# A separate order of work for the tail of a two-layer conditioned attention kernel

**Profiler page.** The page is one execution under the profiler, slowest core; times in us unless marked ns, Lnnn a source line. Parts: engine busy times, 40 slices in busy tenths (PEclk is TensorE's granted clock), DMA queues, the critical chain, the costliest instruction groups (busy, mean ns, idle before and its releaser), DMA issues.

```text
span 481.6 us, 6546 instructions
## 1 busy us (share of the span) xinstructions
PE 425.6 (88%) x2122; PEld 256.4 (53%) x2122; DVE 342.4 (71%) x784; ACT 265.2 (55%) x494; POOL 97.3 (20%) x220
## 2 busy tenths in 40 slices
PE   3858989998988999969979999789989996989886
PEld 0623736333354666735537667446455762467665
DVE  5588778677886977756879877847877743187574
ACT  2400567544659566656586757475856676621412
POOL 6982010000025210022062300120432002211000
PEclk9855799999999999988999999979999998889999
DMA  7732400322140014020600040202300000120001
GB/s 224 247 126 87 133 3 1 100 81 90 46 155 2 1 43 138 3 88 1 213 31 2 1 153 27 89 4 93 106 3 1 1 2 2 44 65 1 0 2 44
DMA packets 22330, 29.58 MB, mean 61 GB/s; under 512 B 3404, under 2 KB 12436, under 8 KB 22296
## 3 DMA queue, kind: packets, MB, share of 16 engines
q1 hardware_dynamic: 21030, 28.11, 18.0%
q10 hardware_dynamic: 1074, 1.05, 0.6%
q0 software_dynamic: 192, 0.01, 0.0%
HBM read 9.75 MB, written 2.10 MB: 25 GB/s over the span
## 4 chain that ended last, share of the span: by engine, by line
PE 65%; DVE 17%; ACT 9%; issue 5%; POOL 3%; DMA 1%; DVEq 0%; ACTq 0%
PE w_ps L1111 16%; PE m_ps L1270 13%; PE y_ps L1298 12%; PE s_ps L1282 10%; DVE negmax L1021 5%; PE w_ps L1133 4%; DVE stats_last L756 3%; ACT zn L668 2%; ACT probs L696 2%; PE w_ps L1238 1%; PE w_ps L1230 1%; ACT k_sb L636 1%; ACT x_in L668 1%; PE m_ps L1111 1%; PE w_ps L1223 1%
## 5 line engine op out<-in xcount | busy, mean ns | idle before, releaser
L1021 DVE TENSOR_REDUCE negmax<-m_ps 128x1 f32<-128x512 f32 x256 | 170.3, 684 | 71.0 <-PE m_ps L1270 70.2
L696 ACT ACTIVATE probs<-s_ps 128x512 f32<-128x512 f32 x256 | 147.5, 597 | 117.4 <-PE s_ps L1282 116.6
L1270 PE MATMUL m_ps<-k_stack,q_stack 126*128 126x512 f32 x256 | 124.8, 497 | 13.6 <-DVE negmax L1021 10.1
L1282 PE MATMUL s_ps<-q_stack,k_stack 128*128 128x512 f32 x256 | 105.8, 418 | 3.1 <-ACT probs L696 3.1
L1270 PEld LDWEIGHTS m_ps<-k_stack,q_stack 126*128 126x128 f32 x256 | 51.9, 203 | 89.8 <-DVE negmax L1021 64.6
L1298 PE MATMUL y_ps<-probs,v_aug 128*32 128x512 f32 x512 | 72.3, 632 | 0.0
L1282 PEld LDWEIGHTS s_ps<-q_stack,k_stack 128*128 128x128 f32 x256 | 49.9, 196 | 15.9 <-ACT probs L696 9.3
L466 POOL TENSOR_TENSOR newton_last<-rstd_last 128x4 f32<-128x4 f32 x27 | 5.3, 198 | 244.3 <-DVE rstd_last L772 242.9
L1133 PE MATMUL w_ps<-ident,zn 128*128 128x128 f32 x88 | 20.4, 333 | 13.6 <-ACT zn L668 10.2
L1133 PEld LDWEIGHTS w_ps<-ident,zn 128*128 128x128 f32 x88 | 12.4, 158 | 22.2 <-issue 11.1
L1111 PE MATMUL w_ps<-w_hi,at_hi 128*128 128x256 f32 (+1 forms) x78 | 24.1, 323 | 0.0
(11 more groups left out here) (256 smaller groups left out, 669.2 us busy)
## 6 DMA issues: line engine op xcount, KB each, us to landing
q_stack<-qk_hi SPq DMA_DIRECT2D x32, 128.0 KB
q_stack<-qk_lo SPq DMA_DIRECT2D x32, 128.0 KB
k_stack<-qk_hi SPq DMA_DIRECT2D x32, 128.0 KB
k_stack<-qk_lo SPq DMA_DIRECT2D x32, 128.0 KB
x_res<-in_x SPq DMA_DIRECT2D x4, 512.0 KB, 3.7
out<-x_res SPq DMA_DIRECT2D x4, 512.0 KB, 3.0
x_in<-in_x SPq DMA_DIRECT2D x3, 512.0 KB, 3.9
embw<-in_L_cond_emb_w SPq DMA_DIRECT2D x1, 1024.0 KB, 7.9
```

The source lines that it names most:

```text
L696: act.activation(probs[:, k % 2, j, :], s_ps[j % 2][:, :], ACT.Exp).then_inc(S["exp"], 1)
L1021: dve.tensor_reduce(negmax[:, g % 2, TT * j + t:TT * j + t + 1], m_ps[M_BANK[TT * h + t]][:, :], AX.X, ALU.max, negate=True).then_inc(S["m ...
L1270: pe.matmul(m_ps[M_BANK[TT * h + t]][:, :], qs[g][0:ROWS_SCORE, j, P * t:P * t + P], ks[g][0:ROWS_SCORE, j, :], start=True, stop=True).the ...
L1282: pe.matmul(s_ps[j % 2][:, :], ks[g][0:ROWS_SHIFTED, j, P * c:P * c + P], qs[g][0:ROWS_SHIFTED, j, :], start=True, stop=True).then_inc(S[" ...
```

**Starting point.**

| what | before |
|---|---|
| time, median of 3 runs | 483.17 us (482.64 to 483.42) |
| the profiled execution's own time | 483.36 us |
| its span | 481.6 us |
| TensorE matmuls busy | 425.6 us (88%) |
| VectorE busy | 342.4 us (71%) |
| ScalarE busy | 265.2 us (55%) |
| GpSimd busy | 97.3 us (20%) |
| last attention product of the last sequence | about 420.9 us |
| issue of the last store | 478.27 us |

**Task.**

```python
def layer0(x, emb):                       # 16 heads of 16, mask of ones
    xn = layer_norm(x) * w + b
    q, k, v = xn @ q_w + q_b, xn @ k_w + k_b, xn @ v_w + v_b
    att = softmax(q . k over the keys, per head)
    y = att @ v
    scale, shift = split(silu(emb) @ emb_w + emb_b)
    h = layer_norm(y) * (1 + scale) + shift
    return x + silu(h) @ out_w + out_b

def layer1(x, emb, src_mask):
    xn = layer_norm(x)
    q, k, v = xn @ Wq + bq, xn @ Wk + bk, xn @ Wv + bv
    k = where(src_mask == 1, -inf, k);  v = where(src_mask == 1, 0, v)
    q = softmax(q, over the 16 of a head);  k = softmax(k, over the tokens)
    attn = einsum('bhse,bhsd->bhed', k, v)
    y = einsum('bhtd,bhed->bhte', q, attn)
    h = layer_norm(y) * (1 + scale) + shift
    return x + silu(h) @ film_out_W + film_out_b
```

**Modification.** The tail gets a table of its own, `TAIL`, for all engines. The two halves of `ln_b` and `ln_c` come each behind its half of `out_a` and `y1`. `k1` goes in front of `qv` 0. `k1t` and `attn` go in front of `softmax_q` and `q1t`. Five counts of `BUSY_TAIL` stay, two of them changed (`film_a` 19 to 17, `out_a` 8 to 14), and two go (`k1t`, `q1t`). The last store is issued in two halves. The loops of GpSimd and VectorE change as ScalarE's and TensorE's do and are left out below.

```diff
--- before.py
+++ after.py
@@ -68,7 +68,19 @@
               "ln_a", "ln_b", "ln_c", "ln_next", "z_a", "z_b", "z_c", "z_next", "softmax_q")
 
 WITH_PRODUCT = [piece for k in range(16) for place in PLACES[k] for piece in place if piece[0] not in NO_PRODUCT]
-BUSY_TAIL = {('film_a',0):19,('out_a',0):8,('z1t',0):24,('k1t',1):1,('q1t',0):2,('film_c',0):20,('out_c',0):15}
+BUSY_TAIL = {('film_a', 0): 17, ('out_a', 0): 14, ('z1t', 0): 24, ('film_c', 0): 20, ('out_c', 0): 15}
+TAIL = [
+    ('ye', 3), ('yt', 3), ('ln_a', 0), ('ln_a', 1), ('ls_a', 0),
+    ('z_a', 0), ('z_a', 1), ('film_a', 0), ('film_a', 1), ('hi_a', 0),
+    ('hi_a', 1), ('out_a', 0), ('ln_b', 0), ('out_a', 1), ('ln_b', 1),
+    ('ls_b', 0), ('z_b', 0), ('z_b', 1), ('z1t', 0), ('z1t', 1),
+    ('k1', 0), ('k1', 1), ('qv', 0), ('k1e', 0), ('qv', 1),
+    ('k1e', 1), ('k1n', 0), ('qv', 2), ('qv', 3), ('k1t', 1),
+    ('k1t', 0), ('attn', 0), ('softmax_q', 0), ('q1t', 0), ('q1t', 1),
+    ('y1', 0), ('ln_c', 0), ('y1', 1), ('ln_c', 1), ('ls_c', 0),
+    ('z_c', 0), ('z_c', 1), ('film_c', 0), ('film_c', 1), ('hi_c', 0),
+    ('hi_c', 1), ('out_c', 0), ('out_c', 1),
+]
 W_BANKS = 3
 BANK = {piece: i % W_BANKS for some in (True, False)
         for i, piece in enumerate(piece for piece in WITH_PRODUCT if (piece[0] in PREPARE) == some)}
@@ -298,11 +310,8 @@
                 if bb is not None:
                     yield name, n, bb
 
-        LAST_ONLY = [(name, n) for k in range(H) for place in PLACES[k] for name, n in place
-                     if name not in NEXT + OWN + PREPARE or (name in ("ye", "yt") and n == G - 1)]
-
         TAIL_TURN = {}
-        for piece_of_tail in LAST_ONLY:
+        for piece_of_tail in TAIL:
             if piece_of_tail[0] not in NO_PRODUCT:
                 TAIL_TURN[piece_of_tail] = (len(TAIL_TURN) + 1) % len(BANKS)
 
@@ -443,9 +452,12 @@
 
             def tail(b):
                 load_last(b)
-                store(b)
-
-                sp.wait_ge(S["stored"], at("stored", b + 1, 16))
+                for n in range(2):
+                    sp.wait_ge(S["oc_set"], at("oc_set", b, n + 1))
+                    sp.dma_start(tiles(out[b])[:, 2 * n:2 * n + 2, :], x_res[:, 2 * n:2 * n + 2, :])\
+                       .then_inc(S["stored"], 16)
+
+                sp.wait_ge(S["stored"], at("stored", b + 1, 32))
 
             batches(sp, step, lambda: None, tail)
...
             def tail(b):
-                for name, n in LAST_ONLY:
+                for name, n in TAIL:
                     piece(name, n, b, True)
```

**After the run.** The edit hardly moved the run time (-0.36%).

The changed kernel takes 481.37 us (median of 8 runs, 480.11 to 483.63), the kernel before 483.08 us (median of 8 runs, 482.36 to 483.85). The ratio is 0.9964, 95% interval 0.9949 to 0.9979: faster by 0.36%, or 1.7 us of 483. The prediction said 480.9 us.

What follows compares the result with a forecast made beforehand. The prediction took the tail, behind the last attention, as one chain of short pieces with nothing beside it. Its terms, 0.7 - 0.2 + 0.9 + 0.2 + 0.7 = 2.3 us, gave 480.9 us, range 480.0 to 482.3.

Steps and rivals of the forecast that it cites:

- The store: At the kernel's end: half of the last store goes earlier, so about 0.7 us less of the 3.30 us from issue to end.
- The statistics behind out_a: Layer norm behind out_a: two of four statistics run while TensorE makes the second half; the chain loses 0.7 us.
- k, v and q up to y1, the product with q: From k to y1: k first, k and v's product beside q's exponential; y1 begins near 460.15, 0.9 us earlier.
- the terms that it names, 2.0, 0.9 and 0.6 us: Up to y1: k and v's product from about 456.4 to 458.4, q's turns 0.9 us, 0.6 us of two copies sticking out.
- The statistics behind y1: Layer norm behind y1: statistics only partly hidden, as VectorE does them ahead of the second half; 0.1 to 0.3 us gained, 0.2 summed.
- The step that failed first: Ahead of out_a: six more constant matmuls end near 434.6 at 0.23 us each; out_a starts late, costing 0.2 us.
- The step that failed second: Rest of the tail: the sum holds no term for a falling clock, which appears only as the way to a slower time.
- the way to a slower time: Out_a and the products: fewer constants let the clock fall, about 3.5 us, ending near 484.4; slower by over 0.2%: chance 0.05.
- the terms of the order: Tail order: 0.7 us from statistics behind out_a, 0.9 from k to y1, 0.2 from statistics behind y1.

**Why the prediction was right in sum and wrong in two of its terms.**

The main cause of the measured 1.7 us lies in the tail alone, the last 60 us behind the last eviction of the attention (ScalarE's copy that ends the last sequence's attention): it fell from a mean of 61.47 us in four traces to 60.05 us in two. Three things shorten it and one gives back. The store in halves saves 0.76 us. The new order saves 1.2 us up to the last layer norm. The new counts of constant matmuls keep the fall of the granted clock out of the products of out_a, the output product of layer 0: in three of four old traces the clock fell there and the second sum of out_a came 17.16 to 17.35 us behind the eviction, now it comes at 16.31 to 16.61, about 0.8 us earlier. Against that, the clock now falls behind film_c's turns (the transposes ahead of layer 1's FiLM block), and the 15 constants ahead of out_c (the output product of layer 1), the first 3 us of them at the half clock, cost 1.16 us.

**The store: 0.7 us forecast, 0.76 measured.** From the end of the last sum to the end 3.36 us became 2.60. With the store in halves as the only change it was 2.60 us again, with one transfer in the changed kernel 3.40.

**The statistics behind out_a: 0.7 us forecast, 0.52 measured.** From the second sum's start to the first combination of the statistics it took 2.03 us and takes 1.51. Two statistics cost 0.75 us, a little more than half of four (1.40), and they start 0.72 us behind the sum's start, where the four started 0.60 behind it.

**k, v and q up to y1, the product with q: 0.9 us forecast, 0.64 measured.** From the first scaling of the layer norm to y1 it took 18.66 us and takes 18.02. From the start of k and v's product to y1 the forecast was right in size (3.75 us, 3.73 measured), though the terms that it names, 2.0, 0.9 and 0.6 us, make only 3.5. But the product of k and v begins 14.29 us behind the scaling, where 13.97 was reckoned with: it starts at 453.83, just behind ScalarE's copies of the turned k, which end at 453.74.

**The statistics behind y1: 0.2 us forecast, 0.03 measured.** From y1's first multiplication to the end of the statistics it was 2.90 us and is 2.87 us. VectorE does the first half's statistics and only then takes the second half, whose multiplication starts 1.40 us behind the first instead of 0.90: most of what the early statistics save behind the second half they cost ahead of it. The forecast had counted this in, at 0.1 to 0.3 us.

**The step that failed first: that 14 constants for 8 ahead of out_a cost 0.2 us.** In the trace the prediction was read from this is about so (out_a's first sum 0.14 us later). But that trace was the exception. In three other traces of the kernel before, out_a's second half ran at a granted clock of 0.50, its sums 2.56 us apart instead of 1.44, and the tail was 1.0 to 1.25 us longer. In all five traces with the new counts the clock fell earlier, in film_a's turns (the transposes ahead of layer 0's FiLM block), where the constants cover it. With the old counts under the new order, it fell in out_a's products again, and the sums were 2.56 us apart. So the counts gain about 0.8 us in the usual execution, where a cost of 0.2 was forecast. The times alone show this less sharply: the ratio with the old counts was 0.9982 (0.9969 to 0.9996), an interval that overlaps the changed kernel's, and that run also had three more constants on the chain, ahead of the turns of k and q. Nor does the old kernel always lose this: with only the store in halves, one more trace of the old order and counts had no fall in its tail at all.

Which of the counts does it can be read in part from the order in time, though it was not tried alone. Rows of film_a's turns, from the second trace of the kernel before and from the first of the changed kernel:

```profile
427.96 1.30 PE L1133 MATMUL w_ps<-ident,zn 128*128 128x128 f32 x4 [1.63 <-DVE zn L841]
425.79 1.44 PE L1145 MATMUL w_ps<-ident,zn 128*128 128x128 f32 x4 [2.06 <-DVE zn L853]
```

With 17 constants ahead of film_a, TensorE stood idle for 2.06 to 2.09 us before these turns, and the clock fell 7.3 to 7.9 us behind the eviction in five traces of five. With 19 it stood idle for 1.61 to 1.64 us, and the clock fell there in one trace of six. The 14 constants ahead of out_a start only at 9.28 us, behind that fall, so they cannot have brought it on; they cover a part of it.

The Trainium skill, "TensorE: Matmul & The Clock Gate", section "What's actually happening", says of the matmuls at the low clock at a kernel's start that their number varies from run to run, with the phase at which the kernel starts. The four traces of the kernel before show the like for a later fall: one unchanged program had it in film_a once and in out_a three times.

**The step that failed second: that the clock is the same as before in the rest of the tail.** The prediction had a falling clock only as the way to a slower time, through out_a and the products, at 3.5 us. It fell behind film_c's turns instead, from about 466.7 to 470.1 us. The 15 constants took 5.12 us instead of 3.70, and out_c's first sum came 2.34 us behind the last low part of its split input instead of 1.18. With ten constants there, the same fall and nothing else changed, it came 1.19 us behind, the tail took 58.86 us, and the ratio was 0.9945 (0.9928 to 0.9962). That the constants at the low clock are the cost is shown by this trace; the interval of its ratio overlaps the changed kernel's. Why the clock falls there is open. It held in all seven traces with the three constants ahead of the turns of k and q, where film_c's turns came 47.7 us or more behind the eviction, and fell in all four without them, where film_c's turns came at 47.3 or less. With only these three put back into the changed kernel it held, but they also moved film_c 0.8 us later, so the two reasons stay unseparated.

The two errors have opposite signs, 1.0 and 1.2 us in the usual execution, and the terms of the order together came 0.6 us short. That the sum, 2.3 us forecast and 1.7 measured, came out this near is luck: the errors of the two clock steps nearly cancel. The 2.48 us by which the first pair of traces differs ahead of the tail is no part of the gain: unchanged instructions took 418.46 and 420.94 us there, in two traces of one and the same changed kernel.

**What to carry to other kernels.**

Constant matmuls that hold TensorE's clock are work on the chain as soon as the clock falls all the same: fifteen of them that ended in time at the full clock made the next sum 1.16 us late when the clock was halved for their first 3 us. Count them so that they end in time at the low clock, and read from more than one trace where the clock falls; one trace of an unchanged kernel misled by 1.0 us here, more than most terms of the sum. In a tail where each piece waits for the last, measure from the last event that both kernels share, not from the start.

**What the runs showed of the hardware.**

Ahead of the tail, the same instructions took between 418.46 and 421.28 us from one execution to the next, and the two traces of the same changed kernel span 2.5 us of that. The granted clock falls in different places of one unchanged kernel: once in film_a's turns (at 0.50 from 429 to 432 us), three times in the products of out_a. Where TensorE had stood idle for 2.06 to 2.09 us ahead of film_a's turns the clock fell there in five traces of five, where it had stood idle for 1.61 to 1.64 us in one of six. The store's last half leaves 2.60 us where the whole left 3.36 us: halving the last transfer took off 0.76 us, not half.
